# New orders of work for units 2 to 5 of the first attention and units 5 to 7 of the second

## The diff under test

On TensorE, in the first attention, each unit's score tile of head 0 moves to the end of the unit before it, ahead of the last `make_qk` or `scores_for_max`. `turn_max` moves up by one place or more, and `make_v(1)` moves from unit 2 to unit 4. In `last_units_a`, `turn_y(0)` and one `scores_for_max` change places with their neighbours. In the second attention, units 5 to 7 get a list of their own, `last_units_b`, in the order of `last_units_a`. ScalarE's list is written out for units 2 to 4 in an order that fits. VectorE takes the maxima of unit 4 after `low_parts` of (1, 1), and copies v in unit 4. In unit 5 of the second attention `add_residual` comes after all four maxima, where it came before the last, and `copy_yT` on ScalarE comes after the last exponential. GpSimd's `feed_forward_weights` moves from unit 2 to unit 5. No instruction is added or taken away.

```diff
--- before.py
+++ after.py
@@ -1218,52 +1218,52 @@
 
         def third_unit_a():
             att.scores(0, 2, 0)
+            att.scores_for_max(0, 3, 2)
             att.scores(0, 2, 1)
-            att.scores_for_max(0, 3, 2)
             att.make_qk(1, 1)
             att.scores(0, 2, 2)
             att.scores_for_max(1, 0, 0)
-            att.scores_for_max(1, 0, 1)
             att.turn_max(0, 3)
-            att.make_v(1)
             att.times_v(0, 1)
             att.scores(0, 2, 3)
+            att.scores(0, 3, 0)
+            att.scores_for_max(1, 0, 1)
             att.scores_for_max(1, 0, 2)
             att.make_qk(1, 2)
 
         def fourth_unit_a():
-            att.scores(0, 3, 0)
             att.scores(0, 3, 1)
+            att.turn_max(1, 0)
+            att.scores(0, 3, 2)
             att.scores_for_max(1, 1, 0)
-            att.scores(0, 3, 2)
-            att.turn_max(1, 0)
             att.scores_for_max(1, 1, 1)
             att.times_v(0, 2)
             att.scores(0, 3, 3)
+            att.scores(1, 0, 0)
             att.make_qk(1, 3)
             att.scores_for_max(1, 1, 2)
 
         def fifth_unit_a():
-            att.scores(1, 0, 0)
             att.scores(1, 0, 1)
+            att.turn_max(1, 1)
+            att.scores(1, 0, 2)
             att.scores_for_max(1, 2, 0)
-            att.scores(1, 0, 2)
-            att.turn_max(1, 1)
+            att.make_v(1)
             att.scores_for_max(1, 2, 1)
             att.times_v(0, 3)
             att.scores(1, 0, 3)
+            att.scores(1, 1, 0)
             att.scores_for_max(1, 2, 2)
 
         def last_units_a():
-            att.scores(1, 1, 0)
             att.scores(1, 1, 1)
             att.turn_o(0)
             att.scores(1, 1, 2)
             att.turn_max(1, 2)
+            att.scores_for_max(1, 3, 0)
             att.scores(1, 1, 3)
-            att.scores_for_max(1, 3, 0)
+            att.turn_y(0)
             att.scores_for_max(1, 3, 1)
-            att.turn_y(0)
             att.times_v(1, 0)
             att.scores(1, 2, 0)
             att.scores_for_max(1, 3, 2)
@@ -1277,6 +1277,32 @@
                 att.scores(1, 3, i)
             ffs[0].turn(0)
             att.times_v(1, 2)
+
+        def last_units_b():
+            B = NB + 1
+            att.scores(B, 1, 0)
+            att.scores(B, 1, 1)
+            att.turn_o(NB)
+            att.scores(B, 1, 2)
+            att.turn_max(B, 2)
+            att.scores(B, 1, 3)
+            att.scores_for_max(B, 3, 0)
+            att.scores_for_max(B, 3, 1)
+            att.turn_y(NB)
+            att.times_v(B, 0)
+            att.scores(B, 2, 0)
+            att.scores_for_max(B, 3, 2)
+            att.scores_for_max(B, 3, 3)
+            att.scores(B, 2, 1)
+            att.project(NB)
+            att.scores(B, 2, 2)
+            att.scores(B, 2, 3)
+            att.turn_max(B, 3)
+            att.times_v(B, 1)
+            for i in range(HG):
+                att.scores(B, 3, i)
+            ffs[1].turn(0)
+            att.times_v(B, 2)
 
         def last_units(p):
             ff, B = ffs[p], NB * p + 1
@@ -1504,9 +1530,8 @@
         second_unit_b()
         third_unit_b()
         fourth_unit_b()
-        for u in range(4, UNITS - 2):
-            unit(1, u)
-        last_units(1)
+        unit(1, 4)
+        last_units_b()
         last_feed_forward()
 
     @block.scalar
@@ -1544,11 +1569,11 @@
                 att.mask_k_act(*inside)
             if before and u != 2:
                 att.mask_k_act(*before)
-            if b == 1 and g == 1:
-                att.copy_yT_act(B - 1)
             if p == 0 and u == 1:
                 high_parts(*at_end)
             att.exponentials(B, g, 3)
+            if b == 1 and g == 1:
+                att.copy_yT_act(B - 1)
             if b == 1 and g == 3:
                 ff.copy(0)
             if u == 0:
@@ -1575,8 +1600,33 @@
             att.exponentials(0, 1, 1)
             att.exponentials(0, 1, 2)
             high_parts(1, 0)
+            att.exponentials(0, 1, 3)
             att.max_row(0, 2)
-            att.exponentials(0, 1, 3)
+            att.mask_k_act(1, 0)
+            att.exponentials(0, 2, 0)
+            att.exponentials(0, 2, 1)
+            high_parts(1, 1)
+            att.exponentials(0, 2, 2)
+            att.max_row(0, 3)
+            att.mask_k_act(1, 1)
+            att.exponentials(0, 2, 3)
+
+        def middle_units_a():
+            att.exponentials(0, 3, 0)
+            high_parts(1, 2)
+            att.exponentials(0, 3, 1)
+            att.exponentials(0, 3, 2)
+            att.max_row(1, 0)
+            att.mask_k_act(1, 2)
+            att.exponentials(0, 3, 3)
+            att.exponentials(1, 0, 0)
+            high_parts(1, 3)
+            att.exponentials(1, 0, 1)
+            att.exponentials(1, 0, 2)
+            att.max_row(1, 1)
+            att.mask_k_act(1, 3)
+            att.exponentials(1, 0, 3)
+            att.copy_o_act(0)
 
         def sixth_unit_a():
             att.exponentials(1, 1, 0)
@@ -1696,8 +1746,7 @@
         att.mask_k_act(0, 1)
         att.max_row(0, 0)
         first_units_a()
-        for u in (2, 3, 4):
-            unit(0, u)
+        middle_units_a()
         sixth_unit_a()
         for u in (6, 7):
             unit(0, u)
@@ -1745,11 +1794,9 @@
                 att.spread_maxima(*n1)
                 att.low_parts(*n2)
                 att.low_x(B + 1)
-            if u == 2 and p == 0:
-                att.maxima(*n2, 0)
             if u == 2:
                 att.low_parts(*inside)
-            if u == 3:
+            if p and u == 3:
                 att.copy_v_dve(B + 1)
             if p == 0 and u == 7:
                 pre.high_parts_dve("b")
@@ -1775,19 +1822,15 @@
                 for j in range(ready, att.piece_count(B)):
                     att.maxima(*n2, j)
                 att.spread_maxima(*n2)
-            elif p == 0 and u == 2:
-                for j in range(1, att.piece_count(B)):
-                    att.maxima(*n2, j)
+            elif p == 0 and u == 4:
+                att.maxima(*n2, 0)
+                att.copy_v_dve(B)
+                att.maxima(*n2, 1)
+                att.maxima(*n2, 2)
                 att.spread_maxima(*n2)
-            elif p == 0 and u == 5:
+            elif u == 5:
                 maxima(*n2)
                 att.add_residual(B - 1)
-            elif u == 5:
-                for j in range(att.piece_count(B) - 1):
-                    att.maxima(*n2, j)
-                att.add_residual(B - 1)
-                att.maxima(*n2, att.piece_count(B) - 1)
-                att.spread_maxima(*n2)
             elif u and n2:
                 maxima(*n2)
             if at_end and u > 1:
@@ -1951,7 +1994,7 @@
                     ffs[p].add_state(0)
             if p and u in (4, 5):
                 att.add_bias(NB * p + u - 4)
-            if p == 0 and b == 0 and g == 2:
+            if p == 0 and u == 5:
                 pre.feed_forward_weights()
 
         pre.clear()
```

## What the kernel has to compute

```python
qkv = jnp.einsum('btc,fc->btf', x, w_qkv)
q, k, v = jnp.split(qkv, 3, axis=-1)          # 16 heads of 8
att = jnp.einsum('bhqd,bhkd->bhqk', q, k) * scale
att = jnp.where(causal[None, None], att, -jnp.inf)
att = jax.nn.softmax(att, axis=-1)
y = jnp.einsum('bhqk,bhkd->bhqd', att, v)
...
x = x + attn_a(layernorm(x))
x = x + ffn(layernorm(x))      # three cycles of a gelu net of four layers, gated
x = x + attn_b(layernorm(x))
x = x + ffn(layernorm(x))
```

## The kernel as it stood

| what | us |
|---|---|
| time, median of 3 runs (lowest to highest) | 145.57 (145.48 to 145.61) |
| the profiled execution: its time | 145.43 |
| the profiled execution: span of its slowest core | 143.7 |
| TensorE busy with matmuls | 131.6 (92%) |
| VectorE busy | 107.8 (75%) |
| ScalarE busy | 94.0 (65%) |
| GpSimd busy | 55.7 (39%) |

### Profiler output for the unedited kernel

The page is one execution under the profiler, slowest core; times in us unless marked ns, Lnnn a source line. Parts: engine busy times, 40 slices in busy tenths (PEclk is TensorE's granted clock), DMA queues, the critical chain, the costliest instruction groups (busy, mean ns, idle before and its releaser), DMA issues. The chain is left out here.

```text
span 143.7 us, 2667 instructions; the slowest of 8 cores (143.3 to 143.7 us)
## 1 busy us (share of the span) xinstructions
PE 131.6 (92%) x911; PEld 80.6 (56%) x911; DVE 107.8 (75%) x290; ACT 94.0 (65%) x223; POOL 55.7 (39%) x105
## 2 busy tenths in 40 slices
PE   6989999999999999899899977989998899999990
PEld 2255667776667555365465664766766556454440
DVE  3789969776866737889699979889997603885992
ACT  7256298868886864472667777869785896364640
POOL 7324046478643780502019764045270250250000
PEclk9999999999999999999999999999999999999999
DMA  4660000000000000000000000000000000000011
GB/s 61 166 210 0 0 5 0 2 0 9 0 0 0 0 5 0 0 0 5 0 0 0 2 0 0 5 0 0 2 5 0 0 0 5 0 0 0 2 36 37
DMA packets 1821, 1.99 MB, mean 14 GB/s; under 512 B 144, under 2 KB 1424, under 8 KB 1808
## 3 DMA queue, kind: packets, MB, share of 16 engines
q1 hardware_dynamic: 1808, 1.83, 4.9%
HBM read 1.57 MB, written 0.26 MB: 13 GB/s over the span
## 5 line engine op out<-in xcount | busy, mean ns | idle before, releaser
L603 DVE TENSOR_REDUCE mw<-ps 128x2 f32<-128x512 f32 (+1 forms) x56 | 36.4, 688 | 8.3 <-PE ps L398 5.4
L528 ACT ACTIVATE probs<-ps 128x384 f32<-128x384 f32 (+1 forms) x64 | 33.1, 543 | 10.9 <-PE ps L427 6.3
L682 POOL TENSOR_TENSOR km<-qk,const_in 96x512 fp32r<-96x512 f32 (+1 forms) x14 | 17.5, 1250 | 32.2 <-DVE qk L584 21.9
L231 PE MATMUL ps<-zeros_h 128*128 128x512 bf16 x86 | 27.6, 420 | 1.4 <-POOL zeros_h L159 1.4
L394 PE MATMUL ps<-km,qk 96*128 96x512 f32 x56 | 23.1, 446 | 0.5 <-POOL km L682 0.2
L446 PE MATMUL ps<-probs,vx 128*32 128x256 f32 (+1 forms) x256 | 15.4, 358 | 0.0
L265 POOL TENSOR_TENSOR rstd<-veps,minus_half 128x2 f32<-128x2 f32 x8 | 5.7, 713 | 24.4 <-DVE veps L260 24.3
L427 PE MATMUL ps<-qk,km 128*128 128x256 f32 x64 | 12.7, 302 | 0.7 <-ACT probs L528 0.7
L691 POOL TENSOR_SCALAR_AFFINE_SELECT probs<-probs 128x256 f32<-128x256 f32 x30 | 11.5, 409 | 4.5 <-ACT probs L528 4.5
L231 PEld LDWEIGHTS ps<-zeros_h 128*128 128x128 bf16 x86 | 7.8, 106 | 9.0 <-issue 4.9
L394 PEld LDWEIGHTS ps<-km,qk 96*128 96x128 f32 x56 | 10.3, 189 | 3.7 <-issue 2.1
(11 more groups left out here) (160 smaller groups left out, 254.1 us busy)
## 6 DMA issues: line engine op xcount, KB each, us to landing
wf_in<-weights_f SPq DMA_DIRECT2D x1, 436.0 KB, 6.6
wb_in<-weights_b SPq DMA_DIRECT2D x1, 389.0 KB, 7.0
X<-x_in SPq DMA_DIRECT2D x2, 128.0 KB, 4.2
wa_in<-weights_a SPq DMA_DIRECT2D x1, 256.0 KB, 4.9
y_out<-X SPq DMA_DIRECT2D x2, 128.0 KB, 1.9
causal_in<-causal SPq DMA_DIRECT2D x1, 128.0 KB, 5.7
const_in<-const SPq DMA_DIRECT2D x1, 66.5 KB, 3.9
```

Of the source, the lines that this page charges most:

```text
L231: nc.tensor.matmul(S["ps"][0:rows, bank, :], S["zeros_h"][:, 0:rows], S["zeros_h"][:], start=True, stop=True)
L528: act.activation(probs[:, u % 2, i, 0:cols], ST[i % 2][:, 0:cols], ACT.Exp, scale=scale).then_inc(S["ex"], 1)
L603: dve.reduce_max(mw[:, u % 2, t, :].rearrange("p (i e) -> p i e", e=DH)[:, heads, 0], MX[n % 3][:, 0:cols].rearrange("p (i k) -> p i k", k ...
L682: pool.tensor_tensor(km[0:SL, g, 0:n, :], qk[0:SL, g, 1, :].bitcast(F32).unsqueeze(1).broadcast_to([SL, n, T]), S["const"]["head_rows"][0: ...
```

## Forecast, written ahead of the run

No engine is full; TensorE sets the pace and loses time in short stalls, and only stalls can go. 145.57 - 0.7 (first attention) - 0.2 (second) gives about 144.7 us, range 143.8 to 145.8 us.

## Timing with the edit

Change in run time: -0.42%.

The changed kernel takes 145.12 us (median of 5 runs, 144.93 to 145.16), where the kernel before, run beside it, takes 145.61 us (145.48 to 145.71). The ratio is 0.9958 with an interval of 0.9943 to 0.9974: 0.5 us less. The prediction was 144.7 us.

The account below looks back on a forecast made before the run.

Parts of the forecast that it names:

- 0.2 us from the second: Second attention: about 0.4 us of stalls could go, later project and add_residual give back about half, so 0.2 us stays.
- First attention, 0.7 us: First attention: a quarter of ScalarE's 2.7 us wait for score tiles, 0.7 us, comes back as earlier ends of units.
- The way to a slower end that was named: turn_max, asked sooner, waits for VectorE's last maximum in three units, 0.2 us each; late N holds TensorE 0.5 us: 146.7 us.
- Second attention, waits of 1.04 us, of which 0.4 us could go: Second attention, TensorE: waits of 0.36 us for y, 0.45 and 0.23 us for exponentials, covered wholly or partly; some 0.4 us goes.
- Second attention, N about 1 us later and half of the gain given back: Second attention: project and add_residual come about 1 us later, N is ready near 115.7 us, giving back about half the gain.
- Moving `make_v` and GpSimd's weight scaling: Moving make_v and GpSimd's weight scaling only shifts work into places that have idle time; no gain or loss was priced.

## Looking back

### Why the prediction was right in its total, and where it was wrong

The forecast was 0.9 us less, as 0.7 us from the first attention and 0.2 us from the second. Measured were 0.49 us less between the medians, in the range and of the forecast sign. The gain came from the other half than forecast: with the second attention's new order alone the kernel went from 145.33 to 144.57 us, and with the first attention's alone it took 145.34 us. The main cause is that ScalarE got its exponentials sooner there: the last eight began 6.64 us after unit 3's `times_v` where it was 7.77 us. One exponential, with its scores, moved ahead of a `times_v` during which ScalarE is idle. With that one and the copy beside it put back, 0.42 us of the 0.74 us won in that stretch was lost. The other 0.32 us was not divided further.

- **First attention, 0.7 us: the step that failed.** The forecast took a quarter of ScalarE's waiting for score tiles as sure to come back, because the matmuls were the same and "only stalls can go". Stalls can also come. TensorE's waits for exponentials did fall, from 1.4 to 0.7 us, but `turn_max`, which had not shown up among the waits, now waited 1.5 us in all, as its weight load shows it; on the matmuls it was 0.30 and 0.78 us. The time from the first `times_v` to the transpose of N went from 24.69 to 24.72 us.
- **The way to a slower end that was named** was this very wait, with 0.2 us in each of three units. It came, in two units, and was 1.08 us, nearly twice the 0.6 us allowed for. The size could have been had from the rows of before. There, the last piece's matmul began at 35.90 us, VectorE's reduction of it at 36.22 us, and its result was out at 37.14 us: 1.24 us from piece to result. The new order left one score tile between the last piece of unit 5 and `turn_max`, some 0.24 us of matmuls. The most of the 1.24 us had thus to become a stall, 0.78 us as the row of the waiting matmul has it. When that last piece was moved ahead of a score tile and `make_qk`, and nothing else was changed, this stall went, the first attention became 0.85 us shorter, and the kernel took 143.83 us where the one before took 145.33 us beside it.
- **Second attention, waits of 1.04 us, of which 0.4 us could go: mis-sized.** Two of the three did go (0.36 and 0.45 us) and one grew (0.23 to 0.39 us), 0.65 us less in all, and the stretch from unit 3's `times_v` to the last net's first layer became 0.74 us shorter (14.47 to 13.73 us). The mechanism named, ScalarE getting the heads sooner, was right, but it was priced by a share of TensorE's waits. The larger part lies on ScalarE: one exponential of 0.6 us was taken out of the row of nine that stood behind an idle time of 1.04 us and put ahead of it. With only that head and `copy_yT` put back, 0.42 us of the 0.74 us was lost (14.15 us), while the waits in TensorE's matmul rows stayed at 0.39 us.
- **Second attention, N about 1 us later and half of the gain given back: wrong.** `add_residual` did start 0.85 us later, counted from unit 3's `times_v`. But the norm's first step stood behind the last maximum in VectorE's list before the change too, so the early `add_residual` had gained nothing for N beyond its own 0.4 us. The last maximum was also done sooner (8.40 us where it was 8.68 us, by the same count). N was begun 0.17 us later, and TensorE did not wait for it.
- **Moving `make_v` and GpSimd's weight scaling** was forecast to be free. With the long wait of `turn_max` taken away the first attention came out 0.82 us shorter than before (24.69 to 23.87 us) with both in their new places, so neither eats up what was won. They were not tried alone.

TensorE did not step over a waiting matmul here: while `turn_max` stood for 0.78 us, the score tile behind it stood as well, though its bank had been read out at 34.6 us, and ScalarE then waited 1.00 us for it. The Trainium skill says so too, on its page "TensorE: Matmul & The Clock Gate", section "Step-by-step: what each phase is for": matmuls stay in program order, and only weight loads are pulled ahead. By that rule the place of every instruction in the list is a promise that what it waits for is done; the trace agrees, with those 0.78 and 1.00 us.

The two slips were of opposite sign, 0.7 us too much in the first attention and 0.5 us too little in the second, and that is why the total came out near the forecast. That is luck, and no evidence for the sum.

### What to carry to other kernels

When instructions are reordered on an engine that runs in order, count for each wait that is moved up how many microseconds of work the new list leaves between the producer's input and the consumer, and compare it with the producer's round trip from the old trace (here 1.24 us from a score piece to its maximum). Put the input of a long round trip ahead of the work that can cover it, not behind: here that one place was worth 0.85 us. And look for work of a second engine that can be moved ahead of a gap in which that engine idles anyway. Here 0.6 us of it, with a copy, was worth 0.42 us, and the waits in TensorE's matmul rows did not show it. Last, before pricing a step that comes later, look at what its reader stood behind in the old list: here 0.85 us later became 0.17 us.

### What the runs showed that was not expected

- One call moved ahead of two others in TensorE's list was worth more than the whole change as it stood: 0.85 us within one core's first attention, and a ratio to the kernel before of 0.9898 where the change has 0.9958.
- The start of the first `times_v` differed among the cores of one execution by up to 0.76 us (24.00 to 24.76 us) with identical programs, and the core that started late ended late by about the same: in the changed kernel core 0 started 0.73 us after core 1 and ended with a span of 143.4 us against 142.6 us. What delayed them was not looked into. A gain of half a microsecond is read more surely from a stretch of one core, or from the shortest of the eight spans, than from the slowest core's span.
